# Layer 0 of a recurrent-attention-MoE kernel written as one sequence of head slots

### What does this kernel compute?

```python
decay = exp(-exp(w)) * (0.5 + 0.5 * tf)
a = a * decay + ekv_t          # forward and backward over time, for ekv and ek
base = sigmoid(r) * (num / maximum(den, 1e-08))
...
q, k, v = x @ Wq, x @ Wk, x @ Wv           # 16 heads of 128
q, k = rope(q), rope(k)
s_full = einsum('bnhd,bmhd->bhnm', q, k) * scale
o = o_cmp * g_cmp + o_slc * g_slc + o_swa * g_swa   # three softmaxes of the scores
return o.reshape(b, n, H * HD) @ Wo
```

### What does the change do?

The loops are written out. Slot p holds the scores, softmax, turning and values of head p-2, v of head p-1, q and k of head p, and output tile p-6; there are 66 slots and four output tiles behind them. q and k have two buffers. The banks are shared out anew: `psv` takes v, the gates and the output tiles, and the freed bank `psd` holds the decay constants. In the prologue the forward sums, backward sums, raw exponentials and the sigmoid's terms of batch 0 lie in PSUM banks that attention does not use yet. w_o is split in 16 pieces of one head, 8 in the prologue and 8 in slots 2 to 11, instead of four pieces of four heads in the prologue. The rotation of q and k on VectorE now stands behind P of its slot; before, both halves stood inside the softmax of the slot.

```diff
+        self.decays = None if decays is None else decays.rearrange("p (b n) -> p b n", b=B)
+        self.front = front
...
+    def in_front(self, u):
+        return self.front is not None and u < self.front["units"]
     def raw(self, u):
+        if self.in_front(u):
+            return self.front["raw"]
         return self.ek_raw[u % self.raws if self.raws > 1 else 0]
+    def forward_sums(self, u):
+        return self.front["fwd"] if self.in_front(u) else self.fwd
+    def backward_sum(self, u, m):
+        return self.front["bwd"][m] if self.in_front(u) else self.bwd[:, m, :]
...
+    def dve_take_decays(self, dve):
+        dve.tensor_copy(self.decays, self.k.wkv["decay"][:]).then_inc(self.s["decays"], 1)
+        dve.wait_ge(self.s["decays"], 1)
+    def decay(self, b, n, apart=True):
+        if self.decays is None or not apart:
+            return self.constant("decay", b, n).to_broadcast([P, T])
+        one = self.decays[:, bass.ds(b, 1), bass.ds(n, 1)].rearrange("p a n -> p (a n)")
+        return one.to_broadcast([P, T])
...
+        dve.tensor_tensor_scan(self.forward_sums(u)[:, 0, :], self.decay(b, n), self.ek[:], 0.0,
...
-        q = sb("q", [P, T])
-        kk = sb("kk", [P, NBLK + T])
-        ksum = kk[:, 0:NBLK]
-        qk = (q[:], kk[:, NBLK:])
+        q = sb("q", [P, 2, T])
+        kk = sb("kk", [P, 2, NBLK + T])
...
-        ps = [ctx.enter_context(nc.psum_tensor(f"ps0_s{i}", [P, 512], F32)) for i in range(3)]
+        wo_raw = (acc, sb("wo_raw", [P, G, C]))
+        banks = ctx.enter_context(nc.psum_tensor("ps0_s", [P, 3, 512], F32))
+        ps = [banks[:, i, :] for i in range(3)]
         psq = [ctx.enter_context(nc.psum_tensor(f"ps0_q{i}", [P, 512], F32)) for i in range(2)]
         psv = ctx.enter_context(nc.psum_tensor("ps0_v", [P, 512], F32))
         pso = ctx.enter_context(nc.psum_tensor("ps0_o", [P, 512], F32))
-        psg = ctx.enter_context(nc.psum_tensor("ps0_g", [P, 512], F32))
+        psd = ctx.enter_context(nc.psum_tensor("ps0_d", [P, 512], F32))
+        cmax = psd[:, DECAYS:DECAYS + TT]
+        front_sg = ps[2]
...
+        wkv = Wkv(k, ctx, "wkv0", 2, PER, decays=psd[:, 0:DECAYS],
+                  front={"units": CC, "raw": psv, "fwd": banks[:, 0:2, :], "bwd": [psq[0][:], psq[1][:]]})
...
+        LAST = HEADS + 2
+        def slot_of(p):
+            return p // H0, p // G, p % G
+        def has_next(p):
+            return p < HEADS - H0
+        def output_of(p):
+            return p - (G + 2) if p >= G + 2 else None
+        def late_piece(p):
+            return {2: 8, 3: 9, 4: 10, 5: 11, 8: 12, 9: 13, 10: 14, 11: 15}.get(p)
...
+                wkv.pool_ekv(pool, 0, 0)
+                wkv.pool_eukv(pool, 0, 0)
                 pool.wait_ge(s["wg_hi"], 1)
                 pool.tensor_tensor(wg16[:, 1], wg[:], wg16[:, 0], ALU.subtract).then_inc(s["wg_lo"], 1)
...
+                split(0)
+                for c in range(1, CC):
+                    wkv.pool_prepare(pool, c % 2, c)
+                    wo_low(2 * c - 2)
+                    y_low(0, c - 1)
+                    wo_low(2 * c - 1)
+                    if c == 1:
+                        split(1)
+                y_low(0, CC - 1)
+                for m in range(2 * CC - 2, 2 * G):
+                    wo_low(m)
+                wkv.pool_prepare(pool, 0, next_unit(0))
+                for p in range(LAST):
+                    b, it, i = slot_of(p)
+                    if p >= 3:
+                        o_low(p - 3)
+                    if i == 1 and has_next(p):
+                        wkv.join(pool, next_unit(it), 0, 0)
+                    if i == 3 and p < HEADS:
+                        wkv.join(pool, this_unit(it), 1, it)
+                    if i == 1 and p < HEADS:
+                        wkv.pool_prepare(pool, 1, this_unit(it))
+                    if i == 3 and p + 1 < HEADS - H0:
+                        wkv.pool_prepare(pool, 0, next_unit(it + 1))
+                    if i == 3 and has_next(p):
+                        y_low(b + 1, it % CC)
+                    if 2 <= p + 1 < H0:
+                        split(p + 1)
+                    if late_piece(p) is not None:
+                        wo_low(late_piece(p))
+                    if p < HEADS:
+                        rope(p, 0)
+                        rope(p, 1)
+                o_low(HEADS - 1)
...
                 for c in range(CC):
...
+                    if c:
+                        y_log(c)
+                    wkv.act_load(act, c % 2, *((0, c + 2) if c + 2 < CC else (3 - c, 0)), c + 1)
                     wkv.act_prepare(act, (c + 1) % 2, c + 1, (c + 1) // 2 + 1)
+                    if c < 2:
+                        split(c)
+                    wo_high(2 * c)
                     wkv.act_log(act, c, 0, 0, c * LAYERS, 0)
...
                     y_invert(c)
...
+                    wo_high(2 * c + 1)
+                    y_high(0, c)
...
+                for p in range(LAST):
+                    b, it, i = slot_of(p)
+                    if p >= 3:
+                        take_o(p - 3)
+                    if p % H0 == 2 and p < HEADS:
+                        gates(b)
+                    if p >= 2:
+                        exps(p - 2)
+                    if 1 <= p <= HEADS:
+                        take_v(p - 1)
+                    if i == 0 and has_next(p):
+                        y_log((b + 1) * CC + it % CC)
+                        if p + G < HEADS - H0:
+                            nb, nc_, _ = next_at(it + 1)
+                            wkv.act_load(act, 0, nb, nc_, next_unit(it) + 1)
+                    if i == 1 and has_next(p):
+                        nb, _, n = next_at(it)
+                        wkv.act_log(act, next_unit(it), 0, nb, n, 0)
+                    if i == 2 and p + G < HEADS:
+                        nb, nc_, _ = this_at(it + 1)
+                        wkv.act_load(act, 1, nb, nc_, this_unit(it) + 1)
+                    if i == 3 and has_next(p):
+                        y_high(b + 1, it % CC)
+                    if i == 3 and p < HEADS:
+                        nb, nc_, n = this_at(it)
+                        wkv.act_log(act, this_unit(it), 1, nb, n, it)
+                    if 2 <= p + 1 < H0:
+                        split(p + 1)
+                    if late_piece(p) is not None:
+                        wo_high(late_piece(p))
+                    if p < HEADS:
+                        swap(p, 0)
+                    if p >= 2:
+                        turn(p - 2)
+                    if i == 3 and p < HEADS:
+                        wkv.act_store(act, this_unit(it), 1, 1, it // CC, it % CC)
+                    if p < HEADS:
+                        swap(p, 1)
+                    if i == 0 and p < HEADS:
+                        wkv.act_prepare(act, 1, this_unit(it), it + 3)
+                    if i == 1 and has_next(p):
+                        y_invert((b + 1) * CC + it % CC)
+                    if i == 2 and p + 2 < HEADS - H0:
+                        wkv.act_prepare(act, 0, next_unit(it + 1), it + 4)
+                take_o(HEADS - 1)
...
+                def project(g):
+                    b = g // H0
+                    if g % H0 == 0:
+                        pe.wait_ge(s["ylo"], b * CC + CC)
+                    pe.wait_ge(s[f"w_ready{g % 2}"], ready(g))
                     for n in range(2):
+                        if g:
+                            pe.wait_ge(s["swapped"], (g - 1) * 2 + n + 1)
                         for c in range(CC):
                             for m, (yp, wp) in enumerate(PARTS):
...
+                                mm = pe.matmul(psq[n][:], w16[:, g % 2, wp, n, c, :], y16[b % 2][:, yp, c, :],
                                                start=c + m == 0, stop=c == CC - 1 and m == 2)
                         mm.then_inc(s["qproj"], 1)
...
+                def project_v(g):
...
                 pe.wait_ge(s["wg_lo"], 1)
...
+                for p in range(LAST):
+                    b, it, i = slot_of(p)
+                    if p % H0 == 2 and p < HEADS:
+                        gates(b)
+                    if p >= 2:
+                        scores(p - 2)
+                    if 1 <= p <= HEADS:
+                        if output_of(p - 1) is not None:
+                            pe.wait_ge(s["acc"], output_of(p - 1) + 1)
+                        if p % H0 == 2:
+                            pe.wait_ge(s["gates_step"], b * 2 + 1)
+                        project_v(p - 1)
+                    if p < HEADS:
+                        project(p)
+                    if output_of(p) is not None:
+                        pe.wait_ge(s["v_sb"], min(p, HEADS))
+                        output(output_of(p))
+                    if p >= 2:
+                        turn(p - 2)
+                        values(p - 2)
+                for n in range(output_of(LAST), GROUPS * CC):
+                    output(n)
...
```

(147 more changed lines are left out.)

388 lines of the change are left out of this document (136 added, 252 removed).

### Where does the old version spend its time?

One profiled execution on the slowest core, in us unless ns is written; L12 is line 12 of the kernel. 1 busy time (PEld: TensorE's weight loads), 2 busy tenths in 40 slices (PEclk: granted clock), 3 DMA queues, 4 the chain that ended last, 5 costly groups with the idle time before them and its releaser, 6 DMA issues. The chain is left out here.

```text
span 2350.2 us, 41986 instructions
## 1 busy us (share of the span) xinstructions
PE 1995.9 (85%) x14177; PEld 1227.9 (52%) x14177; DVE 1613.1 (69%) x3496; ACT 1337.5 (57%) x3199; POOL 1053.6 (45%) x758
## 2 busy tenths in 40 slices
PE   0589988999999999999994579966689898968999
PEld 0355555665566655655652445534466666643444
DVE  7768777877877877866662359944676778753770
ACT  4576766666666566656553324425676767745442
POOL 5666666555556655544540246634332223210440
PEclk9999999999999999999996589987889999988999
DMA  4233332221122221221213954455433334425110
GB/s 176 86 106 102 100 103 92 97 77 67 62 88 97 68 76 60 72 93 61 74 51 135 377 204 148 144 197 158 130 118 118 109 122 136 135 103 193 41 36 22
DMA packets 110015, 260.51 MB, mean 111 GB/s; under 512 B 10672, under 2 KB 39472, under 8 KB 107824
## 3 DMA queue, kind: packets, MB, share of 16 engines
q1 hardware_dynamic: 90320, 208.85, 26.2%
q10 hardware_dynamic: 16992, 41.43, 5.1%
q0 software_dynamic: 2560, 8.39, 1.0%
HBM read 179.46 MB, written 76.02 MB: 109 GB/s over the span
## 5 line engine op out<-in xcount | busy, mean ns | idle before, releaser
L830 PE MATMUL ps_q<-a_y,a_w 128*128 128x512 f16 x1536 | 344.0, 381 | 0.0
L625 POOL TENSOR_TENSOR a_rb<-a_rb,a_rot 128x512 f32<-128x512 f32 x129 | 193.5, 1500 | 284.1 <-ACT a_rb L736 283.6
L830 PEld LDWEIGHTS ps_q<-a_y,a_w 128*128 128x128 f16 x1536 | 148.4, 98 | 177.2 <-issue 3.1
L848 PE MATMUL ps_s<-a_kk,a_q 128*128 128x512 f32 (+3 forms) x512 | 190.2, 481 | 26.2 <-POOL a_kk L629 26.2
L270 DVE TENSOR_TENSOR_SCAN wkv_bwd<-wk_decay,wkv_tail,wkv_fwd 128x512 f32<-128x512 f32 x114 | 202.2, 1798 | 0.1
L883 PE MATMUL ps_g<-a_o,a_wo 128*128 (+1 forms) x768 | 178.0, 382 | 10.3 <-POOL a_o L616 7.9
L837 PEld LDWEIGHTS ps_v<-a_w,a_y 128*128 128x128 f16 x3072 | 176.9, 98 | 15.1
L837 PE MATMUL ps_v<-a_w,a_y 128*128 128x128 f16 x3072 | 182.0, 219 | 0.0
L872 PE MATMUL ps_o<-a_tt_,a_v 128*128 128x512 f32 (+3 forms) x512 | 160.2, 457 | 16.0 <-ACT a_tt_ L756 13.4
L735 ACT ACTIVATE a_rb<-ps_q 64x512 f32<-64x512 f32 x129 | 76.6, 593 | 169.3 <-DVE a_ra L958 167.3
L972 DVE TENSOR_REDUCE a_nmax<-ps_s 128x1 f32<-128x512 f32 (+3 forms) x256 | 125.4, 490 | 64.3 <-PE ps_s L850 60.5
(11 more groups left out here) (286 smaller groups left out, 4769.0 us busy)
## 6 DMA issues: line engine op xcount, KB each, us to landing
a_w<-wqkv_split SPq DMA_DIRECT2D x48, 768.0 KB, 4.3
scratch_numlog<-wkv_nl ACTq DMA_DIRECT2D x40, 512.0 KB, 2.7
wkv_kt<-in_fT ACTq DMA_DIRECT2D x58, 256.0 KB, 2.6
a_wraw<-in_wqkv SPq DMA_DIRECT2D x18, 768.0 KB, 5.3
wqkv_split<-a_w SPq DMA_DIRECT2D x17, 768.0 KB, 6.8
a_stacks<-qk_parts SPq DMA_DIRECT2D x96, 128.0 KB, 2.5
gate_up<-in_gate_up SPq DMA_DIRECT2D x8, 1408.0 KB, 16.1
a_nlc<-scratch_numlog SPq DMA_DIRECT2D x18, 512.0 KB, 4.7
```

The lines of the kernel that those rows point to most:

```text
L625: pool.tensor_tensor(rb[:, n, :], rb[:, n, :], rot[:, 2 * n + 1, :], ALU.mult).then_inc(s["roped"], 1)
L830: mm = pe.matmul(psq[n][:], w16[:, i % 2, wp, n, c, :], y16[b % 2][:, yp, c, :], start=c + m == 0, stop=c == CC - 1 and m == 2)
L848: pe.matmul(cols(ps, j, -lead), q[:, j * P:(j + 1) * P], kk[:, NBLK - lead:NBLK + P * (j + 1)], start=True, stop=False)
```

### What were the times without the change?

| what | value |
|---|---|
| median of 3 runs | 2350.09 us |
| the profiled execution's span | 2350.2 us |
| TensorE matmul busy | 1995.9 us (85%) |
| VectorE busy | 1613.1 us (69%) |
| ScalarE busy | 1337.5 us (57%) |
| GpSimd busy | 1053.6 us (45%) |
| ScalarE and GpSimd busy from 117 to 320 us (203 us, batch 0) | 143.64 and 136.32 us |
| TensorE and VectorE busy from 800 to 1040 us (240 us, batch 2) | 232.54 and 187.16 us |

### Did it help?

Faster: a run takes 2.9% less time than it did.

The kernel after takes 2283.08 us, the median of 4 runs (2278.92 to 2284.62), against 2348.67 us for the kernel before, also the median of 4 runs: a ratio of 0.9713, with a 95% interval of 0.9698 to 0.9728. The profiled execution's span is 2281.6 us, 68.6 us shorter.

What follows compares the result with a forecast made beforehand. The prediction took TensorE to set layer 0's pace. From 2350 us it took 45 us for the slots and 18 us for the prologue, giving 2287, then added 3 us for shared-bank waits: 2290 us, range 2262 to 2322.

Steps and rivals of the forecast that it cites:

- The lead of q and k: Layer 0 slots: q and k made two slots before their scores, so the 25.9 us TensorE waits for rotated k should go.
- PSUM in the slots: Layer 0 slots: no gain counted from decays in PSUM; the forecast used decays and sums in PSUM only for the prologue.
- the even output tile: Attention slots: output moves ahead of turning, giving 2.6 us more cover to the slot that waited 1.50 us for P.
- The prologue: Before the first matmul: about 11 us a chunk instead of 18 in the first two, first matmul near 63 us, 18 us gained.
- The end: Last slots of layer 0: two have no projection; the 8.36 us wait for the last P is split in two, not removed.
- The shared bank: Attention slots: one PSUM bank for v, gates and output adds waits for ScalarE's and VectorE's reads, 3 us added.
- The way to slower: Attention slots: overloaded VectorE brings P late, TensorE waits 2 us in each of 64 slots, 128 us: 2415 us; slower 0.04.

### Why was the prediction right, and which of its steps were not?

**The total.** 2290 us was forecast, 2283 us was measured, inside 2262 to 2322. Both parts were close: 18 us were forecast for the prologue and 22.8 us measured, 45 us for the slots and 47.4 us measured. How the 47.4 us come about was read wrong in part, and that the two figures lie so close is partly luck: written-out loops and decay constants in PSUM gain in the slots too, and the forecast had neither there. TensorE's idle time between its first matmul and the last output product of layer 0 fell from 74.9 to 44.6 us, 30.3 of the 47.4 us. The other 17.1 us are less busy time for the same matmuls; 3.0 us of it fall behind the last turning, where the granted clock was 0.78 before and is 0.91 now, and for the rest no run shows the cause.

**The main cause.** TensorE sets the pace of layer 0, and the chain scores, maxima, exponentials, P, copy of the turned P on the other engines was now and then longer than the work that TensorE had beside it (its cover). The change shortens that chain and evens out the cover: TensorE's busy time between 470 and 950 us rises from 466.22 to 476.55 of 480 us, and the slots of 17.4 to 19.3 us become 16.87 us. With nothing but the hardware loops written out it is 474.13 us already. With the output tile of every fourth slot put back behind the values alone, layer 0 ended 27.1 us later. With q and k projected one slot later, and their rotation back inside the softmax, it ended 34.7 us later. With the decay constants alone back in SBUF it ended 23.1 us later, 19.7 us of it in the slots. These three come to more than 80 us in the slots, where only 47.4 us were gained, so they overlap and are not shares of the gain.

**The lead of q and k.** The prediction credited it with the 25.9 us of waits for the rotated k. They did go, to 3.5 us. But a kernel with one slot of lead less waited for k only once, 7.0 us, and ended layer 0 34.7 us later all the same: it waited 43.0 us for P (16.5 us in the kernel after), and a steady slot took 17.29 instead of 16.87 us. There two products of the rotation, 0.68 us each, stand ahead of the end of P on VectorE, and the first waits for the projection, 83.4 us in 40 slots. What the second slot buys is that they can stand behind P. So the waits for k went as forecast, but the second slot pays by another way, through P. That kernel moved work on ScalarE and GpSimd as well, so the 34.7 us are not the lead's alone.

**PSUM in the slots.** This step failed. The prediction used the decays in PSUM for the prologue only, where they are worth 3.4 us. In the slots they are worth 19.7 us: between 450 and 1000 us a backward scan took 1754 ns before, 1264 ns after, and 2037 ns with only the decays moved back. The 5.01 us scan beside a 4.96 us GpSimd operation, which the prediction read, had to be looked for in the slots as well.

**The loops.** This term was missing, and in the later batches it is the larger part. Writing out the hardware loops of the kernel before, with nothing else changed, ended its layer 0 17.7 us earlier, some 3 us of it by the granted clock at the end. From the first projection of batch 1 to that of the last head it gained 16.1 us, where the whole change gained 25.6 us; in batch 0 it gained nothing. It shortened the same wait for P, from 1.50 to 0.37 us, that the even output tile covers, so it is not a term of its own beside the others; the kernel after with its loops kept was not run, and how much of the 47.4 us needs the written-out code stays open.

**The prologue.** 11 us a chunk was forecast and 11.58 us measured for the second. PSUM operands were rightly named as the main reason: with sums, terms and decays back in SBUF the first matmul came at 74.74 us instead of 57.90, so they give 16.8 us, and 6.0 us are left for the pieces of w_o and the order. Of the Trainium skill, the page "SBUF — State Buffer", section "Who interferes with whom", says that a VectorE instruction with two inputs in SBUF contends with a GpSimd instruction that reads SBUF, and one with at most one such input, outside the modes that use two ports, does not. The traces agree: a scan with both inputs in SBUF took up to 5.01 us beside GpSimd, and the same scan with its decay and its output in PSUM 1.23 us.

**The end.** The wait for the last P, 8.36 us before, was indeed split, in 0.71 and 5.04 us for the last two P, with 1.48 us for v in front: 7.2 us in all. From the last projection to the last output product it takes 54.5 us instead of 47.2 us, since the work of two heads rather than one stands behind it. The first slots are shorter for it, since they hold no scores or values yet.

**The shared bank.** 3 us of new waits were added; the trace has 1.5 us, once, in the slot without a projection. In every other slot q and k lie between v and the output tile. A kernel with q and k ahead of v waited 0.69 us in nearly every slot, 40.6 us in all.

**The way to slower.** It needed VectorE to bring P 2 us late in every slot. Between 340 and 1160 us TensorE waited 0.7 us for P, and VectorE waited 123.7 us for scores: it had room, in part because its scans had become shorter (between 400 and 1100 us it waited 109.0 us for scores, and 81.4 us with the decay constants back in SBUF).

### What carries over to other kernels?

When one engine sets the pace, write down for each slot how much of its work covers the chain on the others, and place movable work (here an output tile that has waited six slots) so that the cover is the same in all slots. Then take off the chain whatever can be done for a later slot. A small vector that is an operand of every scan of VectorE is worth a try in a PSUM bank that has room, if GpSimd runs beside it; look for the stretched rows in the whole kernel, not only where they are longest. And if the change also writes out a hardware loop, time the old kernel with that alone: here it gave 17.7 us that the new order would otherwise have been credited with.

### What did the runs show of the hardware?

A difference of 0.2 us in the start decided which of two engines waited: in the loop VectorE's operation with two scalar operands started 0.05 us behind GpSimd's product and took 1.50 us; with the loop written out it started 0.16 us ahead of it and took 0.54 us, while GpSimd's rose from 1.27 to 1.51 us. The other groups of batches 1 and 2 bear it out: 1.50 to 1.57 us in all six in a loop, 0.54 us in all eight with the loops written out. In batch 0 it took 0.54 us in the loop too. The page "SBUF — State Buffer" of the Trainium skill, section "Who interferes with whom", says that the order of issue, and not the form of the operations, decides which one blocks; these measurements agree with it.

After the wait for the last P the eight matmuls of the values took 4.15 us and an output tile 4.45 us in the kernel before, where the granted clock was 0.78, against 2.81 and 2.76 us in the kernel after at 0.91. The waits ahead were 8.36 and 5.04 us; but with the loops alone written out the wait was 8.22 us and the same two took 2.82 and 2.76 us, and no run here shows what makes the difference.

Some stretching is left: the same operation takes 1.48 us in the slots of the kernel after, in which its operand lies in SBUF and a GpSimd product starts ahead of it. Nothing was run on whether PSUM would help there.
